# Shorter TensorE groups beside a selective scan, with slots moved from the 5x5 stage to attention times V

**Profiler page.** One profiled execution on the slowest core, in us unless ns is written; L12 is line 12 of the kernel. 1 busy time (PEld: TensorE's weight loads), 2 busy tenths in 40 slices (PEclk: granted clock), 3 DMA queues, 4 the chain that ended last, 5 costly groups with the idle time before them and its releaser, 6 DMA issues. The chain is left out here.

```text
span 17470.4 us, 145820 instructions
## 1 busy us (share of the span) xinstructions
PE 13460.8 (77%) x45110; PEld 5717.1 (33%) x45110; DVE 13773.8 (79%) x16228; ACT 9138.4 (52%) x14169; POOL 10818.9 (62%) x6179
## 2 busy tenths in 40 slices
PE   6777777777777777877777777778777778777786
PEld 3333233333333332333333333323333333333332
DVE  4788877888777888778887778887788877888875
ACT  4455555555555555555555555555555555555553
POOL 3666655666656666556666566665566665666655
PEclk8888888888888888888888888888888888888887
DMA  1121111212111211112121112111121211122111
GB/s 52 61 68 64 63 63 55 70 62 70 62 61 61 69 63 64 63 55 69 63 68 63 62 60 68 64 64 63 56 69 63 69 62 61 60 69 64 62 63 48
DMA packets 393263, 1100.01 MB, mean 63 GB/s; under 512 B 59507, under 2 KB 116597, under 8 KB 392231
## 3 DMA queue, kind: packets, MB, share of 16 engines
q1 hardware_dynamic: 392361, 1089.18, 19.2%
HBM read 930.35 MB, written 46.33 MB: 56 GB/s over the span
## 5 line engine op out<-in xcount | busy, mean ns | idle before, releaser
L814 POOL TENSOR_TENSOR hs<-hs,cc 128x1024 f32<-128x1024 f32 x3072 | 7276.5, 2370 | 3336.8 <-DVE hs L801 3212.9
L760 PE MATMUL PY<-hs,ident 128*128 128x512 f32 x12288 | 7008.0, 700 | 638.0 <-POOL hs L814 528.7
L778 ACT ACTIVATE da<-dt,neg_a 128x512 f32<-128x512 f32 x6144 | 4077.9, 713 | 5363.9 <-DVE hs L801 4514.7
L760 PEld LDWEIGHTS PY<-hs,ident 128*128 128x128 f32 x12288 | 2650.5, 222 | 3606.1 <-issue 2564.8
L788 DVE TENSOR_TENSOR PD<-u,PBB 128x512 f32<-128x512 f32 x3072 | 2126.4, 692 | 1082.8 <-PE PBB L750 925.9
L750 PE MATMUL PBB<-bc_s,sel 96*128 96x512 bf16 x3072 | 1308.5, 428 | 1476.0 <-DVE hs L801 1268.0
L789 DVE TENSOR_TENSOR PBB<-u,PBB 128x512 f32<-128x512 f32 x3072 | 2114.4, 688 | 4.7 <-issue 4.4
L810 POOL COPY carry<-hs 128x2 f32<-128x2 f32 x1536 | 337.3, 220 | 2822.2 <-DVE hs L801 2822.1
L801 DVE TENSOR_TENSOR_SCAN hs<-da,carry,PD 128x512 f32<-128x512 f32 x1536 | 1956.1, 1273 | 2.9
L801 DVE TENSOR_TENSOR_SCAN hs<-da,carry,PBB 128x512 f32<-128x512 f32 x1536 | 1926.6, 1254 | 0.0
L801 DVE TENSOR_TENSOR_SCAN hs<-da,PD 128x512 f32<-128x512 f32 x1536 | 1860.0, 1211 | 7.8 <-ACT da L778 5.1
(11 more groups left out here) (214 smaller groups left out, 16642.2 us busy)
## 6 DMA issues: line engine op xcount, KB each, us to landing
cc<-c_rows SPq DMA_DIRECT2D x1536, 512.0 KB, 3.7
work<-f_rows SPq DMA_DIRECT2D x396, 256.0 KB, 4.0
work<-xp SPq DMA_DIRECT2D x396, 54.0 KB, 1.9
f_rows<-work SPq DMA_DIRECT2D x33, 416.0 KB
st<-xn SPq DMA_DIRECT2D x99, 128.0 KB, 2.4
x_back<-x_kept SPq DMA_DIRECT2D x33, 384.0 KB, 4.1
f_rows<-work SPq DMA_DIRECT2D x33, 384.0 KB
sq<-zc SPq DMA_DIRECT2D x396, 32.0 KB, 1.9
```

The lines of the kernel that those rows point to most:

```text
L760: ins = nc.tensor.matmul(PY[:, t, :], ident[:], hs[:, n % NH, t, :], start=(s == 0), stop=(s == DS - 1))
L778: ins = nc.scalar.activation(da[:, n % NS, t, :], dt[:, t, half(hf)], ACT.Exp, scale=neg_a[:, t, s:s + 1])
L814: nc.gpsimd.tensor_tensor(hs[:, n % NH], hs[:, n % NH], cc[:, q % NC, n % PER].unsqueeze(1).broadcast_to([128, DT_T, HALF]), ALU.mult).the ...
```

**Timings so far.**

- time, median of 3 runs: 17483.38 us (17481.4 to 17488.91)
- the profiled execution: 17472.17 us, span 17470.4 us
- busy, share of the span: VectorE 79%, TensorE 77%, GpSimd 62%, ScalarE 52%
- granted TensorE clock, mean: 0.864 of full speed
- one scan step on VectorE (six groups of L788, L789, L801, 11816.8 us / 3072 steps): 3.85 us
- one scan step on TensorE (L760 and L750, 8316.5 us / 3072 steps): 2.7 us

**Task.**

```python
x = x + _L0_conv_ref(_gn(x), ...)  # window attention (4x4 windows, 6 heads), layer norm, MLP 96-384-96 with gelu, layer norm
x = x + _L1_conv_ref(_gn(x), ...)  # selective scan: 3 sequences x 1024 tokens, 256 channels, 16 states
x = x + _L2_conv_ref(_gn(x), ...)  # 5x5 filters that differ from pixel to pixel, 8 heads
x = x + _L3_conv_ref(_gn(x), ...)  # linear attention, a Fourier transform, channel attention, 3x3 depthwise

# the scan of layer 1
def step(h, inp):
    dt_t, B_t, C_t, x_t = inp
    h = h * jnp.exp(dt_t[..., None] * A) + (dt_t * x_t)[..., None] * B_t[:, None, :]
    return (h, jnp.einsum('nds,ns->nd', h, C_t))
```

**Change tried.** Six groups of others on TensorE are issued in pieces, with a new stage number (so, other slots) for each piece: each of the four groups of attention times V in two, the output projection in two, the first MLP product in three, the second in two, each half of the frequency product in two. ScalarE's Gelus follow the first MLP product in three stages. PACE gives stages 18 to 21 of layer 0 two slots each, and fewer slots to the 5x5 stage: 1.45 instead of 1.76 for its first ten stages, 1.06 instead of 1.1 for the other 54. Every stage from attention times V to the middle of the 5x5 stage comes up to 3.4 slots later against the scan, and every stage of layer 3 1.9 slots earlier.

```diff
             for j in range(4):
-                yield 18 + j
-                if j == 0:
-                    pe.wait_ge(S("l0_probs"), 2)
-                else:
-                    pe.wait_ge(S("l0_pv"), j)
                 for g in range(GROUPS):
+                    if g % 4 == 0:
+                        yield 18 + j + g / GROUPS
+                    if g == 0:
+                        if j == 0:
+                            pe.wait_ge(S("l0_probs"), 2)
+                        else:
+                            pe.wait_ge(S("l0_pv"), j)
                     for h in range(HEADS0):
...
-            yield 25
-            pe.wait_ge(S("l0_yT"), 1)
-            for k in range(2):
+            for k in range(2):
+                yield 25 + k / 2
+                if k == 0:
+                    pe.wait_ge(S("l0_yT"), 1)
                 nc.tensor.matmul(PA[0:C, half(k)], wo_c[:], yT[:, half(k)], start=True, stop=False)
                 ins = nc.tensor.matmul(PA[0:C, half(k)], center[:], xg[:, half(k)], start=False, stop=True)
...
-            yield 30
             for t in range(MLP_T):
+                yield 30 + t
                 for k in range(2):
...
-            yield 33
-            pe.wait_ge(S("l0_hidden"), 2 * MLP_T)
-            for k in range(2):
+            for k in range(2):
+                yield 33 + k / 2
+                if k == 0:
+                    pe.wait_ge(S("l0_hidden"), 2 * MLP_T)
                 nc.tensor.matmul(PA[0:C, half(k)], center_g[:], yT[:, half(k)], start=True, stop=False)
...
-            yield 31
             for t in range(MLP_T):
+                yield 31 + t
                 for k in range(2):
                     act.wait_ge(S("l0_up"), 2 * t + k + 1)
                     nc.scalar.activation(hid[:, t, half(k)], PA[:, half(k)], ACT.Gelu, bias=b1[:, t:t + 1]).then_inc(S("l0_hidden"), 1)
...
                 if k:
                     yield 15
                 for g in range(GROUPS):
+                    if g == GROUPS // 2:
+                        yield 14.5 + k
                     ins = nc.tensor.matmul(PA[0:C, HALF * k:HALF * k + MF // 2], vx[:, g, C:2 * C],
...
         PACE = [(0, 1.1), (L0_AT, 1.05), (L0_AT + 9, 1.6), (L0_AT + 10, 0.89), (L0_AT + 14, 1.6), (L0_AT + 15, 0.73), (L0_AT + 17, 1.18),
-                (L0_AT + 21, 1.1), (L0_AT + 29, 1.47), (L0_AT + 32, 1.1), (L1A_AT, 1.1), (L2_AT, 1.76), (L2_AT + 10, 1.1), (L3_AT, 1.3),
+                (L0_AT + 18, 2.0), (L0_AT + 22, 1.1), (L0_AT + 29, 1.47), (L0_AT + 32, 1.1), (L1A_AT, 1.1), (L2_AT, 1.45), (L2_AT + 10, 1.06), (L3_AT, 1.3),
                 (L3_AT + 7, 0.87), (L3_AT + 14, 2.08), (L3_AT + 17, 1.2), (L3_AT + 23, 1.1), (L3_AT + 32, 2.45), (L3_AT + 37, 3)]
```

**Predicted.** The prediction took TensorE as the limit during attention times V and VectorE in the 5x5 stage. Gains of 2 and 3 us less 2 us gave net 3 us x 32 images, about 95 us: 17390 us, range 17230 to 17570.

**Outcome.** The kernel now needs 2.4% more time.

| | before | after |
|---|---|---|
| time, median | 17482.39 us | 17892.77 us |
| ratio after / before | | 1.0238, 95% interval 1.0225 to 1.0251 |
| VectorE busy (span) | 13773.8 us (17470.4) | 13908.8 us (17882.9) |
| VectorE idle (span less busy) | 3696.6 us | 3974.1 us |
| ScalarE instructions | 14169 | 14233 |

A forecast was written before the change was run, and what follows sets the result against it.

The forecast's parts named there:

- the slots: At attention times V, 3.36 added slots put 6.5 us of VectorE's work into idle time: about 2 us gain per image.
- the pieces: Pieces at the MLP output and in the frequency product return part of VectorE's 7.24 us wait, say 3 us per image.
- the Gelus: Gelu pairs in slots 46, 47 and 48: two more 1.28 us table loads and a TensorE wait, 2 us taken back.
- the strongest way to the other side: At slot 48 TensorE waits over 8 us for the last Gelu; 3 us per image lost, 17580 us; slower 0.29.

**Why the prediction was wrong.**

The prediction was 95 us of gain; the change lost 410 us. Per image the prediction added 2 us of gain for the slots, 3 us for the pieces, and took 2 us off for the Gelus. By the runs, in which one part after another was put back, it was 4.8 us of gain for the slots, about 7 us of loss for the pieces and 10.8 us of loss for the Gelus. Two steps failed: the price of the Gelus, which was more than five times as high, and the pieces, whose sign was the other one.

**The main cause.** The change spreads the three Gelu pairs of the MLP over three slots, and the third falls into slot 48, where ScalarE first has an Exp of the scan and two Silus of the preparation of the next unit, with four table loads in all ahead of the pair. TensorE waits 6.95 us for the pair in every image, ScalarE then waits 11.12 us (in the image shown) for TensorE's MLP output, and VectorE, the busiest engine, stands 20.75 us. With that pair alone put one slot earlier the kernel took 17610.88 us instead of 17892.77, and with the Gelus and the product ahead of them in one group 17547.18. So the split of the Gelus cost 346 us, and 282 of them hang on one slot number of one pair. The number of table loads alone does not explain it: with all pieces and as many loads, but the slots of before, the kernel took 17587.63 us, 108 us above the kernel before.

**The slots for the V products (predicted: 2 us gain per image).** The prediction gave the V products more slots so that VectorE's scan work would fill its idle time there. The direction was right and the size too small. The new slots without any piece gave 17324.66 us against 17479.87 for the kernel before beside it, 155 us or 4.8 us per image. VectorE's idle time fell by 284 us, and its busy time rose by 150. In one image of each, the idle time fell less at the V products (from 3.69 + 8.48 = 12.2 us an image to 4.19 + 3.04 + 2.49 + 1.28 = 11.0) than at the MLP (from 3.51 + 7.24 + 6.58 = 17.3 us to 3.26 + 8.35 = 11.6), which moved with them. So the larger part of the gain came in a way that the prediction did not name, and the right sign is in part luck. The two halves of the PACE change, more slots here and fewer in the 5x5 stage, were not run apart.

**The pieces at the MLP output and in the frequency product (predicted: 3 us back per image).** This step had the wrong sign. Cutting the MLP output cost 114 us (17433.04 us whole, 17547.18 in halves, the Gelus in one group in both). The prediction counted on part of VectorE's 7.24 us wait for the broadcast there. But the next reader needs both halves, and the preparation, and with it VectorE, waits for that reader; 1.88 us of PY and 1.88 us of projection between the halves made everything behind them 3.4 us later. Cutting the V products was no gain either: with the new slots and this cut alone the kernel took 17418.51 us, 94 us more than with the new slots and no piece. In one image VectorE saved 2.4 us at a broadcast and lost 5.4 us at the V products' end. The remaining pieces, output projection and frequency product, come to 17433.04 - 17418.51 = 15 us of loss between two kernels whose own spreads are 24 and 19 us: no difference that is clear.

**The Gelus (predicted: two more table loads and a wait, 2 us per image taken back).** The count was right, 64 instructions more over 32 images, each load 1.28 us. The price was not: 346 / 32 = 10.8 us per image. The term allowed for two loads, 2.6 us, and little for the wait. The prediction did name this wait in slot 48, over 8 us of TensorE, as the strongest way to the other side, with a net of 3 us lost per image, which fits 8 us against the 5 us of gain that it took for slots and pieces. The mechanism was the right one, but the gain of the pieces was not there, and VectorE lost more than TensorE's wait. In the trace VectorE ran dry 3.8 us after TensorE's last broadcast, and the chain behind the pair (MLP output, layer norm, copies) then ran with nothing beside it: a gap of 20.75 us against 11.78 with the Gelus in one group. Four loads of 1.28 us, an Exp pair of 1.33 and two Silus of 1.06 and 1.04 us come to about 8.5 us from the second pair's end to the third's start; TensorE, which goes by the order of its list, had work for the first 2.9 us of them and then stood 6.95 us for the pair.

The Trainium skill, page "ScalarE: Activation LUTs", section "What ACT_TABLE_LOAD costs", gives 1283 ns for a load, the same for every set, and the trace agrees (1283 ns mean, 293 times on one line). That page of the Trainium skill adds about 1380 ns of drain to each switch. Here the trace shows none: a Gelu ended at 8537.32, the load ran from 8537.33, and the Exp started at 8538.63, 0.02 us after the load's end. The measurement decides; a switch cost 1.3 us in this place.

**What to carry to other kernels.**

Where the next engine waits for the end of a long group, as here behind the V products and the MLP output, whatever is put between its pieces is added to that wait. A cut is worth trying only where what stands behind the group is needed sooner than the group's own result; no run here shows such a gain. Cutting a group on one engine also moves its partner's work on another: before spreading activations over slots, list what else the partner has in each slot, its functions above all, and take a pair that would be fenced in by another function's tables one slot earlier. Moving slots from a stage where the limiting engine is full to one where it waits was what paid here (155 us gained, while no cut gained anything that is clear of noise), so it should be timed alone first.

**What the runs showed of the hardware.**

VectorE was busy 135 us longer after the change, in the same instructions. 50 us of it are one instruction on 96 x 1 elements, the third step of the group norm's statistics, in VectorE's groups before, then after:

```profile
L314 DVE SCALAR_TENSOR_TENSOR gn<-gn 96x1 f32<-96x1 f32 x132 | 41.4, 313 | 4.7
```
```profile
L314 DVE SCALAR_TENSOR_TENSOR gn<-gn 96x1 f32<-96x1 f32 x132 | 91.2, 691 | 4.7
```

The timeline after, all engines, shows one of them beside the multiply of GpSimd:

```profile
8601.17 2.36 POOL L818 TENSOR_TENSOR hs<-hs,cc 128x1024 f32<-128x1024 f32 x1
8601.90 0.21 DVE L311 BATCH_NORM_AGGREGATE gn<-stats 96x2 f32<-96x12 f32 x1
8602.15 1.39 DVE L314 SCALAR_TENSOR_TENSOR gn<-gn 96x1 f32<-96x1 f32 x1
```

It started inside GpSimd's multiply and ended 0.01 us after it (8603.54 against 8603.53): an operation that elsewhere took 0.21 us was held until the multiply was done. The aggregate ahead of it, with one input, was not held. Of the 132 executions 64 started inside a GpSimd multiply, and each of them ended within 0.02 us of its end; the other 68 took 0.22 us. Before, 32 met a multiply. The Trainium skill, page "SBUF — State Buffer", section "SBUF: two separate sides", describes this as an exclusive lock on a port pair that VectorE instructions with two SBUF inputs share with GpSimd, held for a whole instruction; these lines agree. Four other lines with two such inputs make up 81 us of the rest of the 135, and there too only executions that started beside a GpSimd instruction were long; a sum of two 96 x 96 tiles in layer 3 went from 254 to 1180 ns. So moving slots changes busy time as well, by which VectorE instructions meet a GpSimd multiply: with the new slots and no piece VectorE was busy 150 us longer than before.
